# Reordering VectorE and GpSimd work in three graph layers, and a block count of 39 instead of 40 for the first experts

### Which function is being tuned?

```python
# x: 16 graphs x 512 nodes x 256 features, adj: 16 x 512 x 512, fp32
def _gcn_layer(x, adj, W, b):
    support = jnp.einsum('bnf,fh->bnh', x, W)
    return jnp.einsum('bnm,bmh->bnh', adj, support) + b
def _L0_gnn_ref(batch_graph, adj, W1, b1, W2, b2, W3, b3):
    x = jax.nn.relu(_gcn_layer(batch_graph, adj, W1, b1))
    x = jax.nn.relu(_gcn_layer(x, adj, W2, b2))
    return _gcn_layer(x, adj, W3, b3)
def _L0_ffn_ref(x, Wr, br, W1, b1, W2, b2):          # 8 experts, D=256, H=512
    ...
    probs = jax.nn.softmax(xf @ Wr.T + br, axis=-1)
    top2_prob, top2_idx = jax.lax.top_k(probs, 2)
    comb = jnp.zeros((n, e), x.dtype).at[jnp.arange(n)[:, None], top2_idx].add(top2_prob)
    h = jax.nn.gelu(jnp.einsum('nd,edh->enh', xf, W1) + b1[:, None, :], approximate=False)
    o = jnp.einsum('enh,ehd->end', h, W2) + b2[:, None, :]
    return jnp.einsum('ne,end->nd', comb, o).reshape(b, s, d)
...
x = x + _L0_gnn_ref(_layernorm(x), adj, ...)
x = x + _L0_ffn_ref(_layernorm(x), ...)
x = x + _L1_gnn_ref(_layernorm(x), adj, ...)   # attention over the graph
x = x + _L1_ffn_ref(_layernorm(x), ...)        # 64 experts
```

### Which lines change?

POOL scatters the first rows of graph 0 before it works on either `scale1`. DVE does the residual and the adjacency split of graph 1 ahead of `norm2_apply` of graph 0, does `route_rows` of graph 0 and `route_choose` of graph 1 ahead of the second layer's splits, and moves `norm1_stats` and `route_rows` of graph 1 accordingly. `NBLK` becomes 39, and the loop helper and two conditions take an odd count.

```diff
-NBLK = 2 * TOK // BLK + E0
+NBLK = 2 * TOK // BLK + E0 - 1
...
-        body(n // 2 - 1, 1, False, True)
+        body(n // 2 - 1, 1, False, n % 2 == 0)
+    if n % 2:
+        body(n // 2, 0, False, True)
...
# POOL, couple
                 add_bias(q, 1)
+                if not first:
+                    scatter(q - 1, 0, 0)
                 if not last:
                     scale1(q + 1, 0)
-                if not first:
-                    scatter(q - 1, 0, 0)
-                if not last:
                     scale1(q + 1, 1)
...
# DVE, couple
                 if not first:
-                    norm2_apply(q - 1, 0)
                     residual_stats(q - 1, 1)
                     split_adj(q, 1)
+                    norm2_apply(q - 1, 0)
                 split_mix(q, 0)
...
                     route_scores(q - 1, 1)
+                    route_rows(q - 1, 0)
+                    route_choose(q - 1, 1)
+                split_layer(q, 0, two_feat, two_lo)
                 if not last:
                     norm1_stats(q + 1, 0)
                 if not first:
-                    route_rows(q - 1, 0)
-                split_layer(q, 0, two_feat, two_lo)
-                if not first:
-                    route_choose(q - 1, 1)
+                    route_rows(q - 1, 1)
                 if not last:
                     norm1_stats(q + 1, 1)
                 split_layer(q, 1, two_feat, two_lo)
-                if not first:
-                    route_rows(q - 1, 1)
...
# DVE, after the couples
+            residual_stats(NQ - 1, 1)
             norm2_apply(NQ - 1, 0)
-            residual_stats(NQ - 1, 1)
...
-                pool.wait_ge(s_out[h], 16 * T * (NBLK // 2))
+                pool.wait_ge(s_out[h], 16 * T * ((NBLK + 1 - h) // 2))
...
-                if not (last or (h == 0 and isinstance(q, int) and q == NBLK // 2 - 1)):
+                if not (isinstance(j, int) and j + 2 >= NBLK):
```

More of the change, by code:

```diff
@@ L348, in couple @@
                 add_bias(q, 1)
-                if not last:
-                    scale1(q + 1, 0)
                 if not first:
@@ L353, in couple @@
                 if not last:
+                    scale1(q + 1, 0)
                     scale1(q + 1, 1)
```

### What does the profiler show before the change?

One profiled execution on the slowest core, in us unless ns is written; L12 is line 12 of the kernel. 1 busy time (PEld: TensorE's weight loads), 2 busy tenths in 40 slices (PEclk: granted clock), 3 DMA queues, 4 the chain that ended last, 5 costly groups with the idle time before them and its releaser, 6 DMA issues. The chain is left out here.

```text
span 2518.6 us, 40451 instructions
## 1 busy us (share of the span) xinstructions
PE 2094.6 (83%) x12352; PEld 1546.0 (61%) x12352; DVE 1598.5 (63%) x3423; ACT 1223.5 (49%) x1756; POOL 1074.2 (43%) x1237
## 2 busy tenths in 40 slices
PE   5887798785299999997689999999999959999950
PEld 5776687675288888886244444444444438888840
DVE  5665656563266666664477777777777746766747
ACT  3333343331166666664355555556555516776730
POOL 2235433443133333333624455445544235777750
PEclk9998898897599999998699999999999989999985
DMA  6343233401455555553311212111131005555539
GB/s 255 127 144 137 80 144 111 151 26 47 154 178 178 179 177 178 179 155 100 119 67 68 69 57 94 64 51 53 59 114 34 4 29 174 189 173 184 186 125 354
DMA packets 161723, 312.85 MB, mean 124 GB/s; under 512 B 37564, under 2 KB 101281, under 8 KB 157568
## 3 DMA queue, kind: packets, MB, share of 16 engines
q1 hardware_dynamic: 129408, 269.73, 32.2%
q0 software_dynamic: 32256, 42.40, 5.0%
HBM read 205.65 MB, written 152.64 MB: 142 GB/s over the span
## 5 line engine op out<-in xcount | busy, mean ns | idle before, releaser
L1565 ACT ACTIVATE c_att<-c_att 128x1024 f32<-128x1024 f32 x256 | 270.8, 1058 | 282.9 <-DVE c_att L1756 280.3
L1756 DVE TENSOR_TENSOR c_att<-c_p_s,adj 128x1024 f32<-128x1024 f32 x256 | 299.7, 1211 | 91.7 <-PE c_p_o L1308 85.8
L869 POOL DMA_INDIRECT moe_y<-b_y,b_goal x160 | 170.6, 1066 | 365.0 <-DVE b_y L951 326.3
L1999 POOL DMA_INDIRECT moe_y<-d_y,d_goal x256 | 256.8, 1003 | 115.4 <-ACT d_y L1970 51.7
L1295 PEld LDWEIGHTS c_p_s<-c_xcth,c_xpth 32*128 32x128 f32 x512 | 48.0, 185 | 244.2 <-DVE c_att L1756 125.9
L117 PE MATMUL b_p_y<-b_w2h,b_hh 128*128 128x256 f32 x640 | 186.5, 291 | 6.8 <-DVE b_hl L123 6.8
L1295 PE MATMUL c_p_s<-c_xcth,c_xpth 32*128 32x512 f32 x512 | 129.2, 503 | 64.0 <-DVE c_att L1756 62.7
L118 PE MATMUL b_p_y<-b_w2l,b_hh 128*128 128x256 f32 x640 | 178.7, 279 | 0.0
L119 PE MATMUL b_p_y<-b_w2h,b_hl 128*128 128x256 f32 x640 | 178.6, 279 | 0.0
L123 DVE TENSOR_TENSOR b_hl<-b_ht,b_hh 128x512 fp32r<-128x512 f32 x160 | 110.7, 692 | 103.3 <-ACT b_ht L1065 103.3
L333 POOL DMA_INDIRECT moe_in<-a_xn,a_rows x128 | 136.7, 1068 | 57.6 <-issue 31.0
(11 more groups left out here) (235 smaller groups left out, 6052.6 us busy)
## 6 DMA issues: line engine op xcount, KB each, us to landing
b_w<-in_moe_w SPq DMA_DIRECT2D x80, 512.0 KB, 4.4
moe_in<-a_zeros SPq DMA_DIRECT2D x65, 520.0 KB, 11.3
d_xin<-moe_in SPq DMA_DIRECT2D x64, 520.0 KB, 3.6
adj<-in_adj SPq DMA_DIRECT2D x32, 1024.0 KB, 6.2
b_xin<-moe_in SPq DMA_DIRECT2D x40, 520.0 KB, 6.1
c_g<-moe_y SPq DMA_DIRECT2D x32, 512.0 KB, 4.4
moe_y<-c_zeros SPq DMA_DIRECT2D x32, 512.0 KB, 6.9
d_w<-in_moe_w SPq DMA_DIRECT2D x64, 256.0 KB
```

What stands on the lines that cost most here:

```text
L869: pool.indirect_dma_start(out=m["moe0_y"], out_offset=bass.IndirectOffsetOnAxis(ap=goal[:, h, t:t + 1], axis=0), in_=y[:, h, t, :], in_off ...
L1565: act.activation(part, part, ACT.Tanh).then_inc(att_ready, 1)
L1756: dve.tensor_tensor(att[:, u % 2, 2 * c:2 * c + 2, :], p_s[:, 2 * c:2 * c + 2, :], adj[:, h, u % T, :].unsqueeze(1).broadcast_to([P, 2, N] ...
L1999: pool.indirect_dma_start(out=m["moe1_y"], out_offset=bass.IndirectOffsetOnAxis(ap=goal[:, h, t:t + 1], axis=0), in_=y[:, h, t, :], in_off ...
```

### What were the times without the change?

| | before |
|---|---|
| three runs, median | 2519.37 us |
| profiled execution, own time | 2520.38 us |
| profiled execution, span | 2518.6 us |
| TensorE matmul (PE) busy | 2094.6 us (83%) |
| DVE busy | 1598.5 us (63%) |
| ScalarE (ACT) busy | 1223.5 us (49%) |
| POOL busy | 1074.2 us (43%) |
| PE busy, 100 to 600 us | 405.51 us, granted clock 0.90 |
| PE busy, 660 to 1180 us | 497.81 us, granted clock 0.98 |

### What happened to the run time?

Change in run time: -5.0%.

| | before | after |
|---|---|---|
| median of the runs | 2520.07 us (10 runs) | 2395.51 us (9 runs, 2392.8 to 2402.14) |
| ratio | | 0.9499, 95% interval 0.9481 to 0.9517 |
| profiled execution, own time / span | 2520.38 / 2518.6 us | 2400.82 / 2399.0 us |
| PE / DVE / POOL busy | 2094.6 / 1598.5 / 1074.2 us | 2068.7 / 1586.8 / 1072.6 us |

The change takes 5.0% off. The engines do almost the same work; what goes is time in which TensorE did nothing. First the page after, its picture of the span (40 slices, 60 us each): in the graph couples, from the second slice to the eighth, PE is 9 throughout, and the granted clock too.

The account below looks back on a forecast made before the run. TensorE was taken to set the pace in both changed stages. Gains of 52 + 17 + 30 - 8 + 12.5, about 104 us, or about 110 us with the tail, gave 2410 us; predicted 2408 us, range 2380 to 2445 us.

Parts of the forecast that it names:

- The adjacency wait: Graph couples: with residual and split first on DVE, some 52 of TensorE's 60 us wait for the adjacency's low part return.
- The clock behind that wait: Mix after the adjacency wait: its first half runs slow from idle time; 2.4 us per couple, 17 us in seven, go.
- The members: Second graph's expert members: they come about 4.5 us earlier, as route_choose no longer stands behind a split; about 30 us less.
- Minus 8 us, for a norm that now holds up what is behind it: DVE in the couples: 8 us taken off the gain for what norm2_apply still holds up of split_mix, DVE being denser.
- One block of the experts: First experts: the last block is always spare, and dropping it saves 12.5 us at TensorE's pace.
- A few us behind the last couple: Tail after the last couple: a few us less, since the residual goes ahead there too.
- The feared case: Waits only move to split_mix and first norm behind POOL's scatters, cancelling all gains: about 2522 us; within 0.5% given 0.04.

### Why was the prediction right, and its terms sized?

The time fell from 2520.07 to 2395.51 us, 124.6 us, where 2408 us was forecast. The mechanism was right. The sum of about 110 us was some 25 us low for the two stages that it speaks of, which became 122.7 us (graph layers) and 12.1 us (first experts) shorter, 134.8 us in all. That the total came out only 15 us from the forecast is in part luck: the attention stage, which the sum doesn't have, was longer after the change (below).

The main cause is that TensorE no longer waits in the graph couples for VectorE instructions that stood behind something not urgent. Its waits for the low part of the second graph's adjacency went from 60.0 us to none, and those for the expert members from 37.4 to 4.5 us, together 92.9 us of idle time. Most of the other 30 us of the graph stage are products that had run at the lower clock behind these waits. Between 67 and 420 us TensorE is now busy 351.91 of 353 us, where it was busy 290.15.

- *The adjacency wait: 52 of 60 us.* All of it went. With the second graph's residual and adjacency split alone put ahead of the first graph's norm on VectorE (2456.02 us), the wait was gone as well and the graph stage 65.7 us shorter, though POOL's order was as before. That VectorE's order alone is enough for this wait was right.
- *The clock behind that wait: 17 us, 2.4 us in each of seven couples.* The granted clock in the couples rose from 0.91 to 1.00. Filling the wait with useless products kept the clock at 1.00 and cut the first half of the mix behind it (the product of adjacency and features) from 5.2 to 2.9 us, which is 2.3 us in each of six couples. Behind the first couple's wait, of only 2.36 us, the first half took 90.08 - 85.73 = 4.4 us, so 1.4 us go there: some 15 us in all, by these rows.
- *The clock behind the member waits: put at nothing.* It fell there too (0.68 from 570 to 575 us before the change). The last mix product starts 113.8 us earlier; the adjacency waits are 60.0 us of it, and the six member waits ahead of this mark 28.2 us. The other 25.6 us are not idle time: about 15 us as above, and about 11 us behind the member waits. With the expert choice on VectorE and the scatter on POOL alone moved forward (2471.32 us), the same difference gave 11.0 us as well.
- *The members: 30 us.* 32.9 us of idle time went. With the choice and the scatter alone moved forward, these went and the adjacency wait kept 55.8 us.
- *Minus 8 us, for a norm that now holds up what is behind it.* There was nothing to take off: the norm still waits 2.73 us for POOL, but TensorE has no wait for it inside the couples. This is owed to POOL's order, which the prediction mentions only by its effect: with its first scatter alone put back behind the reciprocal root, TensorE waited 23.4 us in the couples for the norm's result, and the kernel took 2421.23 us, 25.7 us more than the change.
- *One block of the experts: 12.5 us.* That stage is 12.1 us shorter, and 12.4 us with 39 blocks alone.
- *A few us behind the last couple, since the residual goes ahead there too.* From the last product of the last couple to the first experts it took 75.4 us before (595.7 to 671.1) and 72.3 us after (476.1 to 548.4), but for another reason: TensorE's wait for the norm's result there fell from 7.0 to 4.1 us, since POOL's last scatters end earlier. With the residual alone put ahead, that wait stayed at 7.0 us; with the choice and the scatter alone moved forward it was 2.7 us. The residual's place there gave nothing.

What was not foreseen is on the other side: the attention stage, which the change doesn't touch, took 857.4 us in the profiled execution after and 842.6 before, at a granted clock of 0.94 and 0.96. In the six experiments it lay between these two, 842.7 us with 39 blocks alone and 853.6 us with the wait filled by 36 products, so the lower block count alone does not lengthen it. Each kernel has one profile, so these runs don't tell a spread of that stage from run to run from an effect of the earlier stages. The medians differ by 124.6 us, 10 us less than the two stages gained, which suggests that it is not the profiled execution alone; the cause stays open.

The feared case, new waits as long as those that went, did not come: the split of the first mix on VectorE and the norm behind which it now stands are late, but not late enough to be waited for.

On the clock, the Trainium skill, "TensorE: Matmul & The Clock Gate", section "What's actually happening", says that the array's clock depends on how busy TensorE has been lately and is halved when it has stood idle. The trace agrees: behind the 10.07 us of idle time the first half of the mix took 5.2 us, and with the idle time filled 2.9 us.

### What carries over to other kernels?

On an engine with a fixed order, put what the busiest engine needs next ahead of what the next stage needs later, and judge the order by what an instruction *waits for*, not only by how long it runs: here a norm of 3 us that waited 8.55 us for POOL cost TensorE 10 us of idle time and 2.3 us of slower products. When an instruction is moved on one engine, look at who consumes its result on the others, for their order may have to move with it: the statistics moved back on VectorE cost 25.7 us until POOL scattered first. And look at each occurrence of a wait, and not only at its total: of the seven adjacency waits the first was 2.36 us and the others 8.8 to 10.1 us, and the idle time was not the whole price of any of them, since the products behind it ran at a lower clock, behind the shorter member waits too.

### What did the runs show of the hardware?

Two engines ran slower beside each other where no semaphore joins them. In the profile after the change, norm2_apply's four operations on VectorE took 3.08 us beside POOL's bias additions (VectorE from 427.39 us on, POOL from 427.34 us on for 2.97 us), and 1.35 us after the last couple, where POOL added no bias; VectorE's timeline:

```profile
479.07 1.35 DVE L159 TENSOR_SCALAR a_xn<-x,a_mv,a_rs 128x256 f32<-128x256 f32 x4
```

The same holds the other way: a scatter's issue on POOL that takes 0.97 us took 1.82 us beside the adjacency split (422.32 to 424.65 us on VectorE); POOL's timeline:

```profile
421.27 0.97 POOL L335 DMA_INDIRECT moe_in<-a_xn,a_rows  x1 [0.30 <-issue]
422.54 1.82 POOL L335 DMA_INDIRECT moe_in<-a_xn,a_rows  x1 [0.30 <-DVE a_mv L145]
```

The Trainium skill, "SBUF — State Buffer", section "SBUF: two separate sides", says that VectorE and GpSimd share one pair of ports and that, where a VectorE operation uses that pair, the one which comes first holds it for its whole instruction. The norm's times fit that, but no run here took one of the two engines' work away to show it, and none shows whether the slower issue of the scatter has the same cause.

Also, the clock fell behind short idle times, but not behind all. With 36 useless products in the adjacency wait TensorE stood idle for only 1.96 us, until 531.61 us, and was busy right before; the granted clock averaged 0.73 from 530 to 535 us and 0.93 in the next 5 us, and the first half of the mix took 4.6 us. In the same run it averaged 0.66 from 385 to 390 us, behind 1.87 us of idle time, and stayed at 1.00 from 165 to 170 us behind 0.69 us and from 458 to 463 us with 0.86 us; with the residual put ahead it stayed at 1.00 from 283 to 288 us behind 1.24 us.
